# A graph-attention and expert layer on one core: layer norm, transposes and mean moved into the node stage

## What was changed

The layer norm's terms are worked out for eight tiles at a time inside the node stage. ScalarE normalizes each tile. TensorE turns it by an ordinary product with a 128 x 129 matrix, the identity beside a column of ones, so that each half's result carries its row sums as a 129th column. One copy per tile, of 258 columns, stores both halves, by ScalarE for tiles 0 to 39 and by VectorE for 40 to 48. `hnT` is stored tile by tile, and the mean is a sum over its 129th columns. The node turns use one set of four banks, the token turns the other four.

```diff
-        hnT = big[:, 0:2 * PADDED].rearrange("p (k n) -> p k n", k=2)
+        hnT_all = big[:, 0:TILES * 2 * (P + 1)]
+        hnT = hnT_all.rearrange("p (t k n) -> p k t n", t=TILES, k=2)
...
 # TensorE
-                if not isinstance(i, int) or i >= 2:
-                    pe.wait_ge(nodes_added, i - 1)
+                if not isinstance(i, int) or i >= 1:
+                    pe.wait_ge(nodes_added, i)
-                        mm = pe.matmul(psum[c * ROWS:(c + 1) * ROWS, 4 * b + h, 0:tiles * F_OUT],
+                        mm = pe.matmul(psum[c * ROWS:(c + 1) * ROWS, h, 0:tiles * F_OUT],
...
-                    mm = pe.transpose(bank[2 * q + k][:, 0:P], tokens[:, q, k * P:(k + 1) * P], ident[:, :])
-                mm.then_inc(xn_turned, 1)
+                    mm = pe.matmul(bank[4 + q][:, k * (P + 1):(k + 1) * (P + 1)], tokens[rows, q, k * P:(k + 1) * P],
+                                   ident_one[rows, :], start=True, stop=True, skip_group_check=True)
+                mm.then_inc(tokens_turned, 1)
+            for i in range(6):
+                turn_nodes(i, i % 4, 2)
+            def turn_both(i):
+                for q in range(4):
+                    turn_nodes(4 * i + q + 2, (q + 2) % 4, 2)
+                    for t in range(2):
+                        turn_tokens(8 * (i - 1) + 2 * q + t, (2 * q + t) % 4)
+            turn_both(1)
+            with pe.Fori(2, 5) as i:
+                turn_both(i)
+            for q in range(3):
+                turn_nodes(22 + q, (22 + q) % 4, 1 if q == 2 else 2)
+                for t in range(2):
+                    turn_tokens(32 + 2 * q + t, (2 * q + t) % 4)
+            for n in range(38, TILES):
                 turn_tokens(n, n % 4)
...
-                        mm = pe.matmul(bank[f % 4][:, 0:n], w1[...], hnT[:, k, at], ...)
+                        mm = pe.matmul(bank[f % 4][:, 0:n].rearrange("p (t n) -> p t n", n=P), w1[...], hnT[:, k, at, 0:P], ...)
 # ScalarE
-                act.activation(hnT[:, 0, at], bank[2 * q][:, 0:rows], ACT.Identity,
-                               accum_out=mean_parts[:, 0, tile]).then_inc(xnT_ready, 1)
+            def normalize_token(n, q):
+                act.activation(tokens[rows, q:q + 1, :], X[rows, at, :], ACT.Identity, scale=moments[rows, 4, at],
+                               bias=moments[rows, 5, at]).then_inc(tokens_ready, 1)
+            def copy_hnT(n, q):
+                act.wait_ge(tokens_turned, n + 1)
+                act.copy(hnT_all[:, at], bank[4 + q][:, 0:2 * (P + 1)]).then_inc(hnT_ready, 1)
+            with act.Fori(1, 5) as g:
+                node_stds(g)
+                act.wait_ge(node_terms_ready, g + 1)
+                for n in range(8):
+                    normalize_token(8 * g + n, n % 4)
+                    copy_hnT(8 * g + n - 2, (n - 2) % 4)
+            node_stds(5)
+            node_stds(6, 1)
+            for n in range(38, 40):
+                copy_hnT(n, n % 4)
+            act.wait_ge(node_terms_ready, 6)
+            for n in range(40, TILES):
+                if n == TILES - 1:
+                    act.wait_ge(node_terms_ready, 7)
+                normalize_token(n, n % 4)
 # VectorE
+            def node_variances(g, done, n=8):     # five operations on 8 columns, then node_vars_ready
+            def node_terms(g, n=8):               # waits for the square root; reciprocal and one product
+            with vec.Fori(1, 5) as i:
                 for q in range(4):
-                    add_nodes(4 * i + q + 1, (q + 1) % 2, 2)
+                    add_nodes(4 * i + q + 1, 2)
                     scale_nodes(4 * i + q + 4, q)
                     take_stats(4 * i + q, 2)
+                    if q == 0:
+                        node_terms(i - 1)
+                node_variances(i, 4 * i + 4)
+                step.restart()
...
-            layer_norm_terms(stats, moments, 2)
-            normalize_tokens(TILES - 1, 0)
...
-            with vec.Fori(0, (TILES - 1) // 4 - 1) as i:
-                for q in range(4):
-                    copy_hnT(4 * i + q + 1, (q + 1) % 4, 4 * i + q)
-                    normalize_tokens(4 * i + q + 4, (q + 1) % 4)
+            node_variances(5, 24)
+            node_variances(6, 25, 1)
+            node_terms(5)
+            node_terms(6, 1)
+            for n in range(40, TILES):
+                copy_hnT(n, n % 4)
+            vec.wait_ge(hnT_ready, TILES)
+            step(vec.tensor_reduce(mean_col[:, :], hnT[:, :, :, P], AX_X, ALU.add))
```

More of the change, by code:

```diff
@@ L236, in gnn_ffn @@
         run_f = sb("run_f", [P, LIST])
-        ident = sb("ident", [P, P])
+        ident_one = sb("ident", [P, P + 1])
+        ident = ident_one[:, 0:P]
         ident_b = sb("ident_b", [P, P], BF16)
@@ L287, in gnn_ffn @@
         bias_all = sb("bias_all", [P, F_OUT])
-        mean_parts = sb("mean_parts", [P, 2, TILES])
         mean_col = sb("mean_col", [P, 2])
@@ L417, in gnn_ffn @@
         nodes_turned = sem("nodes_turned")
-        pad_cleared = sem("pad_cleared")
+        node_stats_done = sem("node_stats_done")
+        node_vars_ready = sem("node_vars_ready")
+        node_stds_ready = sem("node_stds_ready")
+        node_terms_ready = sem("node_terms_ready")
+        tokens_ready = sem("tokens_ready")
+        tokens_turned = sem("tokens_turned")
+        hnT_ready = sem("hnT_ready")
         squares_started = sem("squares_started")
@@ L549, in _ @@
             pool.iota(run_i[:, :], pattern=[[1, LIST]], base=0, channel_multiplier=LIST).then_inc(iota_ready, 1)
-            step(pool.memset(ident[:, :], 1.0))
+            step(pool.memset(ident_one[:, :], 1.0))
             pool.affine_select(out=ident[:, :], in_=ident[:, :], compare_op=ALU.is_equal, fill=0.0, base=0,
@@ L838, in turn_nodes @@
             def turn_nodes(i, q, tiles):
-                b = q % 2
                 pe.wait_ge(nodes_built, i + 1)
-                if not isinstance(i, int) or i >= 2:
-                    pe.wait_ge(nodes_added, i - 1)
+                if not isinstance(i, int) or i >= 1:
+                    pe.wait_ge(nodes_added, i)
                 pe.sem_inc(squares_started, 1)
@@ L851, in turn_nodes, with turn_tokens @@
                 mm.then_inc(nodes_turned, 1)
-            for i in range(4):
-                turn_nodes(i, i, 2)
-            with pe.Fori(1, 6) as i:
-                for q in range(4):
[L857 to L866, removed]
-                    mm = pe.transpose(bank[2 * q + k][:, 0:P], tokens[:, q, k * P:(k + 1) * P], ident[:, :])
-                mm.then_inc(xn_turned, 1)
-            for n in range(5):
+            def turn_tokens(n, q):
+                pe.wait_ge(tokens_ready, n + 1)
+                if not isinstance(n, int) or n >= 4:
+                    pe.wait_ge(hnT_ready, n - 3)
+                rows = slice(0, LAST if isinstance(n, int) and n == TILES - 1 else P)
+                for k in range(2):
+                    mm = pe.matmul(bank[4 + q][:, k * (P + 1):(k + 1) * (P + 1)], tokens[rows, q, k * P:(k + 1) * P],
[4 more added lines that the diff above has]
+            def turn_both(i):
+                for q in range(4):
+                    turn_nodes(4 * i + q + 2, (q + 2) % 4, 2)
[9 more added lines that the diff above has]
+            for n in range(38, TILES):
                 turn_tokens(n, n % 4)
-            with pe.Fori(1, (TILES - 1) // 4) as i:
-                for q in range(4):
-                    turn_tokens(4 * i + q + 1, (q + 1) % 4)
             pe.wait_ge(mean_spread, 1)
@@ L887, in hidden_layer @@
                         pe.wait_ge(hidden_ready, q - 3)
-                    at = slice(s * 512, s * 512 + n) if isinstance(s, int) else bass.ds(s * 512, n)
+                    at = slice(s * 4, s * 4 + n // P) if isinstance(s, int) else bass.ds(s * 4, n // P)
                     for k in range(2):
-                        mm = pe.matmul(bank[f % 4][:, 0:n], w1[:, f // 4, k, (f % 4) * P:(f % 4 + 1) * P],
-                                       hnT[:, k, at], start=(k == 0), stop=(k == 1))
+                        mm = pe.matmul(bank[f % 4][:, 0:n].rearrange("p (t n) -> p t n", n=P), w1[:, f // 4, k, (f % 4) * P:(f % 4 + 1) * P],
+                                       hnT[:, k, at, 0:P], start=(k == 0), stop=(k == 1))
                     mm.then_inc(hidden_summed, 1)
@@ L902, in output_layer @@
                     mm.then_inc(moe_ready, 1)
-            pe.wait_ge(xnT_ready, 2 * TILES)
-            pe.wait_ge(xnT_half_ready, TILES)
-            pe.wait_ge(pad_cleared, 1)
+            pe.wait_ge(hnT_ready, TILES)
             hidden_layer(0, 0, 512)
@@ L1140, in _ @@
[L1140 to L1143, removed]
+            def normalize_token(n, q):
+                if not isinstance(n, int) or n >= 4:
+                    act.wait_ge(tokens_turned, n - 3)
+                at = slice(n, n + 1) if isinstance(n, int) else bass.ds(n, 1)
+                rows = slice(0, LAST if isinstance(n, int) and n == TILES - 1 else P)
```

(85 more changed lines are left out.)

## The computation

```python
x = x + _L0_gnn_ref(_layernorm(x, axis=-1), ...)          # 6250 nodes x 256, 100000 edges, 4 heads x 64
    # alpha = softmax over the edges of a node; out = sum(alpha * feats[col]) + bias; relu(out)
h = _layernorm(x, axis=-1)                                # the second layer norm
x = x + _L0_ffn_ref(h, ...)[0]
    # logits = mean(h over nodes) @ Wr + br; two softmaxes, top 2 of 8 experts for all nodes
    # out = sum over the two experts of w_e * (gelu(h @ W1[e] + b1[e]) @ W2[e] + b2[e])
    # layer_norm(out + h) * gamma + beta
```

## The kernel as it stood

| | |
|---|---|
| time, median of 3 runs | 2161.67 us (2159.01 to 2163.38) |
| the profiled execution's own time | 2160.47 us |
| its span | 2158.7 us |
| busy in the span: PE, DVE, ACT, POOL | 63%, 75%, 59%, 55% |
| chain that ended last: POOL, PE, issue, DVE, DMA, ACT | 27%, 23%, 19%, 13%, 11%, 4% |

### One profiled run, no edit

One profiled execution on the slowest core, in us unless ns is written; L12 is line 12 of the kernel. 1 busy time (PEld: TensorE's weight loads), 2 busy tenths in 40 slices (PEclk: granted clock), 3 DMA queues, 4 the chain that ended last, 5 costly groups with the idle time before them and its releaser, 6 DMA issues.

```text
span 2158.7 us, 67165 instructions
## 1 busy us (share of the span) xinstructions
PE 1355.4 (63%) x21303; PEld 1010.2 (47%) x21303; DVE 1615.1 (75%) x5141; ACT 1282.3 (59%) x5599; POOL 1180.6 (55%) x1160
## 2 busy tenths in 40 slices
PE   1122226563466677677667766766776467999997
PEld 0111115442355555455555555555555223666666
DVE  7998599997478788787887787877877893444444
ACT  2766274440478787878778788788787223222231
POOL 2477008886677777777777777777777320000000
PEclk9555559995666656765665566567556557999998
DMA  7000003237433333333333333333333001000000
GB/s 254 4 7 6 19 17 50 39 50 20 136 108 106 107 106 107 105 108 106 107 106 107 105 108 106 107 106 107 107 106 108 9 0 44 20 20 19 19 19 22
DMA packets 121269, 157.08 MB, mean 73 GB/s; under 512 B 65333, under 2 KB 91273, under 8 KB 120714
## 3 DMA queue, kind: packets, MB, share of 16 engines
q0 software_dynamic: 59264, 121.41, 22.7%
q1 hardware_dynamic: 61962, 35.16, 6.2%
HBM read 135.72 MB, written 20.77 MB: 72 GB/s over the span
## 4 chain that ended last, share of the span: by engine, by line
POOL 27%; PE 23%; issue 19%; DVE 13%; DMA 11%; ACT 4%; DVEq 1%; ACTq 0%; SPq 0%; POOLq 0%
POOL arena L602 15%; DMA arena<-table,idx 9%; PE psum L890 8%; PE psum L900 8%; POOL parts L586 7%; POOL parts L573 5%; PE psum L807 4%; DVE arena L1508 4%; DMA parts<-arena,put 1%; PE psum L867 1%; ACT w_prod L980 1%; PE psum L770 1%; DVEq L436 1%; ACT X L978 1%; DVE ez L1531 1%
## 5 line engine op out<-in xcount | busy, mean ns | idle before, releaser
L602 POOL DMA_INDIRECT arena<-table,idx x880 | 849.2, 965 | 268.7 <-issue 213.6
L1508 DVE SCALAR_TENSOR_TENSOR arena<-arena,shrink,psum 128x65 f32 x1760 | 491.4, 279 | 65.4 <-DVE arena L1508 2.9
L1088 ACT ACTIVATE arena<-psum,neg_max 128x64 f32<-128x64 f32 x1760 | 385.1, 330 | 125.5 <-DVE mx L1576 125.3
L807 PE MATMUL psum<-arena 64*32 64x65 f32 x14080 | 273.0, 282 | 8.4 <-DVE arena L1508 3.2
L770 PE MATMUL psum<-ident_b,in_bucket 128*128 128x128 bf16 x220 | 54.3, 247 | 343.9 <-DVE ez L1531 338.7
L1068 ACT COPY ss_blocks<-ss_rows 32x4 f32 x1760 | 247.6, 187 | 13.2 <-issue 5.5
L807 PEld LDWEIGHTS psum<-arena 64*32 64x32 f32 x14080 | 215.5, 133 | 43.8 <-issue 16.0
L670 PE MATMUL psum<-arena 128*96 128x64 f16 (+1 forms) x1744 | 91.6, 207 | 214.0 <-DVE arena L1346 149.8
L787 PE MATMUL psum<-ident,arena 128*128 128x128 f32 x880 | 222.0, 404 | 2.2 <-DVE arena L1547 2.2
L795 PE MATMUL psum<-ident,arena 128*128 128x128 f32 x880 | 222.2, 400 | 1.8 <-ACT arena L1088 1.3
L586 POOL DMA_INDIRECT parts<-arena,put x120 | 172.2, 1435 | 63.1 <-issue 34.1
(11 more groups left out here) (272 smaller groups left out, 2406.0 us busy)
## 6 DMA issues: line engine op xcount, KB each, us to landing
arena<-table,idx POOLq DMA_INDIRECT x880
table<-arena SPq DMA_DIRECT2D x49, 132.0 KB
X<-in_x_dram SPq DMA_DIRECT2D x1, 6144.0 KB
out_dram<-arena SPq DMA_DIRECT2D x12, 512.0 KB, 2.9
parts<-arena SPq DMA_DIRECT2D x4, 1040.0 KB, 9.6
parts<-arena,put POOLq DMA_INDIRECT x232, 2.7
arena<-parts SPq DMA_DIRECT2D x12, 256.0 KB, 4.8
arena<-in_L_ffn_W_dram SPq DMA_DIRECT2D x4, 512.0 KB, 4.9
```

What stands on the lines that cost most here:

```text
L602: pool.indirect_dma_start(rows_ring[:, c, :], None, table, bass.IndirectOffsetOnAxis(ap=idx[:, c:c + 1], axis=0)).then_inc(rows_gathered[j ...
L807: mm = pe.matmul(bank[3 + 2 * b + e][h * ROWS:(h + 1) * ROWS, c * (F_OUT + 1):(c + 1) * (F_OUT + 1)], probs[at, b, c * P + h * ROWS:c * P ...
L1088: e = act.activation(probsT[:, b, at], bank[b][:, at], ACT.Exp, bias=neg_max[:, LANES * j + 1 + c:LANES * j + 2 + c])
L1508: ins = vec.scalar_tensor_tensor(here, here, shrink[:, j % 3, n:n + 1], bank[3 + 2 * (j % 2) + e][:, c * (F_OUT + 1):(c + 1) * (F_OUT + 1) ...
```

## Measured

About level: a run takes 0.17% less time than it did.

The changed kernel takes 2157.24 us (median of 16 runs, 2154.55 to 2160.38), the kernel before on the same chip 2160.67 us (16 runs). The ratio is 0.9983, with a 95% interval of 0.9975 to 0.999: faster, by 3.4 us. The prediction's sum had 13.5 us.

What follows compares the result with a forecast made beforehand. The prediction took VectorE as full in the node stage, then 39.5 us of normalizing, turning and copying behind the last statistics, transposes in front. 39.5 - 11 - 15 = 13.5 us saved; it named 2149 us, range 2139 to 2165.

Steps and rivals of the forecast that it cites:

- The prediction's sum: Whole kernel: 39.5 us behind the last statistics, less 11 remaining there and 15 of node-stage growth, saves 13.5 us.
- the sum for eight tiles: Node stage: VectorE's time with short operations and waits of TensorE's queue added, expected at 10.4 us for eight tiles.
- the old work: VectorE in the node stage before: two tiles every 1.92 us, 7.7 us for eight tiles.
- short operations: VectorE in the node stage: short dependent operations gained, about 1.6 us for each eight tiles, estimated from their kind.
- the right wait: TensorE's queue in the node stage: the next node turn stands behind two token turns, with one set of banks.
- the forecast 15 us: Node stage: its expected growth from the work moved under it, about 15 us.
- What remains behind the last statistics: After the node stage's last statistics: nine tiles remain, some 11 us.
- The clock: TensorE in the node stage: full granted clock expected with ordinary products, leaving VectorE and ScalarE as the limit.
- The other side: Clock stays at 0.50, TensorE needs 3.4 us per pair, stage grows 33, tail takes 15: about 2170 us; chance a quarter.
- the 0.32 taken from the transposes: TensorE: an instruction of the old token turns took 0.32 us at half clock; new turn expected as four instructions per tile.
- the 0.13 for a slower kernel: Whole kernel: chance 0.13 of slower, beside 0.73 faster and 0.14 within 0.2%.
- Transposes do not hold the clock: TensorE: transposes kept clock 0.50 even at 86% busy; a stage mixing real products with transposes had 1.00 at 61%.

## Review

### Why the prediction was wrong: the queue's wait was under-sized

The measured gain is 3.4 us where 13.5 were summed up, because the node stage grew by 26.7 us, not by 15, while the part behind the last statistics shrank from 39.5 us to 7.8. The main cause is the order in TensorE's queue. A group's first token turns (the products that turn normalized tiles) wait for ScalarE to normalize rows whose terms VectorE has only just made; the next node turn (which turns sums into node rows) stands behind them, and VectorE then waits for that node turn. So the work of the three engines adds up along one chain, and no engine is full. VectorE's waits for node turns sum to 13.4 us of the 26.7. With the token turns one node turn later, and nothing else changed, these waits fell to 2.1 us, the stage's growth to 15.3 us, and the kernel took 2149.82 us, 13.8 us under the kernel before (ratio 0.9935, against 0.9983 for the change).

The step that failed is the sum for eight tiles: "with the waits of TensorE's queue ... I expect 10.4 us for eight tiles". It was made of 7.7 us of the old work, 1.6 us of short operations and so 1.1 us of waits. The prediction named the right wait, and under-sized it: measured were 2.5 us per group on average, in groups of 13.3, 13.3, 12.6 and 12.0 us. The short operations were under-sized too: they lengthened VectorE's work by 2.7 us per group. That the groups came to 10.4 us in part once the order was mended is luck and no proof of the sum: 7.7 + 2.7 = 10.4 us is VectorE's own pace with no wait in it, as the groups without such a wait show (10.4 us with the later turns, alone or with fillers). Over the stage the forecast 15 us are, by the same shares, about 6 us of waits and 9 of short operations; measured were 13.4 and 13.3.

- *What remains behind the last statistics* was forecast at 11 us and measured at 7.8. Nine normalizes back to back took 4.53 us, 0.50 us each, where a lone one shows 0.60. This made up for 3 of the 12 us that the stage lost against the forecast.
- *The clock* was forecast full. It was full for part of each group: mean 0.74 to 0.80, as TensorE sat idle for 2.1 and 2.3 us between groups, and the first pairs of token turns after that took 2.09 us against 1.16. Filler products in the idle places, whose results nothing reads, held it at 1.00 in three of the four groups; with them alone VectorE's waits for node turns sum to 8.5 us, where the later turns left 2.1. So the clock is the smaller cause. The table gives the time from VectorE's reciprocal ahead of the first scaling to the sum of the mean, in one profiled execution each, and the mean granted clock of the four groups:

| stage, us | products as in the change | with filler products |
|---|---|---|
| token turns as in the change | 86.3, clock 0.77 | 81.2, clock 0.97 |
| token turns one node turn later | 75.9, clock 0.79 | 74.2, clock 0.93 |

  The kernel before had 91.3 us. The order is worth 10.4 us at the clock that it found and 7.0 at the fuller one; the clock is worth 5.1 us in the old order and 1.7 in the new, where VectorE sets the pace. The two are not additive: the half clock hurts mostly because its longer turns stand in front of the node turn.
- *The other side*, a clock that stays at 0.50 and a kernel of 2170 us, did not come. Its price was also too high: at the half clock a pair of token turns and a node turn took 2.09 + 0.73 us, not 3.4, since the product took 0.26 us per instruction and not the 0.32 taken from the transposes. The quarter that it was given does not go with the 0.13 for a slower kernel, and the sum gives 2148.2 us, where 2149 was named.
- *Transposes do not hold the clock* was read rightly: the granted clock was 0.50 in a stretch of the kernel before that was 86% busy with them. The Trainium skill says in "TensorE: Matmul & The Clock Gate", "Part 4: PE-mode transpose", that the full clock does not engage for transpose mode; that stretch agrees. But it did not follow that ordinary products pay. In a kernel with transposes in the token turns, which leaves out the sums for the mean, the groups' mean clock was 0.65, and yet the kernel took 2153.05 us (ratio 0.995), less than the change: a pair of transposes took 1.11 us at the half clock, a pair of products 2.09.

What stays open: the first group after the light part of the stage kept 11.4 us even with the later turns and the fillers, at a clock of 0.73; holding the clock there was not tried. Two sets of banks for the node turns beside the token turns were not tried either, since all eight are taken; with the later turns 2.1 us of waits for node turns are left for them to win.

### What to carry to other kernels

When work is moved under a stage that is bound by one engine, do not only add up each engine's busy time: look at what stands in the queue in front of the instruction that the bound engine waits for. If the moved work waits for something that the bound engine has just made, put it at least one step later in the queue, so that it is ready when its turn comes; here that shift alone was worth 10 us, on a change that had won 3.4 without it. A stage in which no engine is full after the change, with short idle times that name one another in turn, was the mark of such a chain here. And price short dependent operations on the bound engine from a timeline, with the pauses between them.

### What the runs showed of the hardware that was not expected

At one granted clock, what a turn costs goes nearly by its count of instructions: four transposes of 128x128 took 1.11 us at the half clock and 0.66 at the full, eight instructions of the 128x129 fp32 product 2.09 and 1.16. From the kernel with transposes, where the granted clock was 0.50 in the first of these lines and 1.00 in the other two:

```profile
1726.42 1.11 PE L866 MATMUL psum<-ident,arena 128*128 128x128 f32 x4
1727.67 0.51 PE L854 MATMUL psum<-arena,ident 32*32 32x128 f32 x32
1728.11 0.66 PE L866 MATMUL psum<-ident,arena 128*128 128x128 f32 x4
```

As a pair of transposes at the half clock costs what a pair of products costs at the full one, either choice came to nearly the same groups (11.9 us with transposes at a mean clock of 0.64, 11.7 with products and fillers at 1.00).

Short operations in a chain cost more than their busy time. The five that make the variances of eight tiles kept VectorE busy for 1.06 us and lengthened its step by 2.0 us, with 0.32 us of idle time ahead of the first and 0.49 behind the last.
